# The third score round and the attention product moved between the halves of K

### What does this kernel compute?

```python
# attention
qkv = x @ c_attn_w + c_attn_b
q, k, v = split(qkv)                        # 16 heads of 32
k = concat([cond @ uk_w.T + uk_b, k])       # 129 keys
v = concat([cond @ uv_w.T + uv_b, v])
scores = q @ k.T / sqrt(32); scores = where(kj <= qi + 1, scores, -10000) + mask
x = x + (softmax(scores) @ v) @ c_proj_w + c_proj_b
# modulated layer
w = scale * weight * cond[:, None, :]
w = w * rsqrt(sum(w * w, axis=2) + 1e-8)
E = x.reshape(b, 512, 128)
x = x + (w @ E).reshape(b, 128, 512)
```

### Which lines change?

TensorE in a middle step ran score rounds 1, 2 and 3 with 8 products of V behind each, K's first half, AV of both batches, K's second half, the two output projections, Q, and the modulated layer. It now runs round 1, 8 products of V, round 2, 16 products of V, K's first half, round 3, AV of batch 0, K's second half, AV of batch 1, and the rest as before. So that this fits in PSUM, K's second half goes to bank 3 of `att`, Q to banks 1 and 2 of `att`, and AV to the second banks of `A` and `B`. VectorE's order follows: it keeps V, and takes half of the row maxima of batch 1, before it copies the third round. GpSimd scales y of batch 1 before all of that batch's normalization, not after its first quarter. The last step keeps its order.

```diff
+        def k_columns(c):
+            return columns(A, c) if c < 2 else att[:, 3, 256 * (c - 2):256 * (c - 2) + 256]
+
+        def q_columns(c):
+            return columns(att[:, 1:3], c)
+
+        def av_bank(p, b):
+            if p.k >= PAIRS - 2:
+                return att[:, b, :]
+            return B[:, 1, :] if b else A[:, 1, :]
...
                 normalize(p, 0, range(NC))
                 if back:
                     scale_y(p.at(-1), 0)
-                if ahead:
-                    normalize(p, 1, range(0, 1))
                 if back and ahead:
                     scale_y(p.at(-1), 1)
-                normalize(p, 1, range(1 if ahead else 0, NC))
+                normalize(p, 1, range(NC))
...
                 row_max(p, 0, 0, 6)
                 keep_scores(p, 1)
                 row_max(p, 0, 6, H)
+                if not ahead:
+                    keep_scores(p, 2)
+                    row_max(p, 1, 0, H)
+                    return last_step(p)
+                row_max(p, 1, 0, 8)
+                keep_v(p, 0)
+                keep_v(p, 1)
                 keep_scores(p, 2)
-                row_max(p, 1, 0, H)
-                if not ahead:
-                    return last_step(p)
-                keep_v(p, 0)
+                row_max(p, 1, 8, H)
                 if back:
                     keep_aT_lo(p.at(-1), 0)
                 invert_sum(p, 0)
                 if back:
-                    keep_v(p, 1)
...
             def project_q(p, back):
                 for c in range(NC):
-                    if p.k > 1 and c % 2 == 0:
-                        pe.wait_ge(x1_done, p.at(-2).count(2, c // 2 + 1))
+                    if p.k == 1 and c == 0:
+                        pe.wait_ge(dn_step, 1)
                     w = slice(P * c, P * c + P)
-                    last = three_products(columns(B, c), [((w_hi[:, n, w], w_lo[:, n, w]), x_moving(p, n))
+                    last = three_products(q_columns(c), [((w_hi[:, n, w], w_lo[:, n, w]), x_moving(p, n))
...
-                    pe.wait_ge(qlo_done, p.count(2, b + 1))
+                    if p.k > 1:
+                        pe.wait_ge(x1_done, p.at(-2).count(2, b + 1))
...
-            def scores_and_v(p, back):
+            def score_round(p, r):
+                units = ROUNDS[r]
+                if r:
+                    pe.wait_ge(s_kept, p.count(8, units[0]))
+                for n in units:
+                    b, c, at = n // NC, n % NC, n - units[0]
+                    to = slice(KPAD * at, KPAD * at + KPAD)
+                    for m, (q, k) in enumerate(((q_hi, k_hi), (q_hi, k_lo), (q_lo, k_hi))):
+                        for j in range(HC):
+                            rows = slice(HD * j, HD * j + HD)
+                            last = nc.tensor.matmul(att[:, j, to], q[rows, c, b, :], k[rows, c, b, :],
+                                                    start=(m == 0), stop=(m == 2))
+                last.then_inc(s_done, 1)
+
+            def scores_and_v(p, plan):
 
                 v_steps = project_v(p)
                 pe.wait_ge(qlo_done, p.count(2, 2))
                 pe.wait_ge(klo_done, p.count(1, 1))
-                if not back:
+                if p.k == 0:
                     pe.wait_ge(k_zero, 2)
                 if p.k > 1:
                     pe.wait_ge(alo_done, p.at(-2).count(2, 2))
-                for r, units in enumerate(ROUNDS):
-                    if r:
-                        pe.wait_ge(s_kept, p.count(8, units[0]))
-                    for n in units:
-                        b, c, at = n // NC, n % NC, n - units[0]
-                        to = slice(KPAD * at, KPAD * at + KPAD)
-                        for m, (q, k) in enumerate(((q_hi, k_hi), (q_hi, k_lo), (q_lo, k_hi))):
-                            for j in range(HC):
-                                rows = slice(HD * j, HD * j + HD)
-                                last = nc.tensor.matmul(att[:, j, to], q[rows, c, b, :], k[rows, c, b, :],
-                                                        start=(m == 0), stop=(m == 2))
-                    last.then_inc(s_done, 1)
-                    for _ in range(8):
+                for r, products in enumerate(plan):
+                    score_round(p, r)
+                    for _ in range(products):
                         next(v_steps, None)
 
...
-                scores_and_v(p, back)
-                if not ahead:
-                    return last_step(p)
                 if not back:
+                    scores_and_v(p, (8, 8, 8))
                     image_rows()
                     demod_sums(p)
                     turn_image_rows()
-                if ahead:
                     project_k(p.at(1), 0)
+                    pe.wait_ge(unit_kept, 3)
+                    project_k(p.at(1), 1)
+                    project_q(p.at(1), back)
+                    return
+                if not ahead:
+                    scores_and_v(p, (8, 8, 8))
+                    return last_step(p)
+                scores_and_v(p, (8, 16))
+                project_k(p.at(1), 0)
+                score_round(p, 2)
+                attend(p.at(-1), 0)
                 pe.wait_ge(s_kept, p.count(8, 8))
-                if back:
-                    for b in range(2):
-                        attend(p.at(-1), b)
-                if not back:
-                    pe.wait_ge(unit_kept, 3)
-                if ahead:
-                    project_k(p.at(1), 1)
+                project_k(p.at(1), 1)
+                pe.wait_ge(v_kept, p.count(2, 2))
+                attend(p.at(-1), 1)
                 if p.k == 1:
                     pe.wait_ge(wp_lo_done, 2)
                     pe.wait_ge(l_lo_done, 2)
                 for b in range(2):
-                    pe.wait_ge(v_kept, p.count(2, b + 1))
-                    if back:
-                        project_out(p.at(-1), b)
-                if ahead:
-                    project_q(p.at(1), back)
-                    pe.wait_ge(klo_done, p.at(1).count(1, 1))
-                if not back:
-                    pe.wait_ge(dn_step, 1)
-                if back and p.at(1).k < LAST.k:
+                    project_out(p.at(-1), b)
+                project_q(p.at(1), back)
+                pe.wait_ge(klo_done, p.at(1).count(1, 1))
+                if p.at(1).k < LAST.k:
                     modulated(p.at(-1), A)
```

More of the change, by code:

```diff
@@ L430, in keep_q_hi @@
                 for c in range(2 * half, 2 * half + 2):
-                    last = nc.scalar.activation(qc_hi[:, c, :], columns(B, c), ACT.Identity, bias=qbias[:, c:c + 1])
+                    last = nc.scalar.activation(qc_hi[:, c, :], q_columns(c), ACT.Identity, bias=qbias[:, c:c + 1])
                 last.then_inc(qhi_done, 1)
@@ L438, in keep_k_hi @@
                     nc.scalar.activation(k_hi[:, c, :, 0:P],
-                                         columns(A, c).rearrange("p (b t) -> p b t", b=2), ACT.Identity,
+                                         k_columns(c).rearrange("p (b t) -> p b t", b=2), ACT.Identity,
                                          bias=kbias[:, c:c + 1])
@@ L542, in keep_aT_hi @@
                 for c in range(NC):
-                    last = nc.scalar.activation(aT_hi[:, b, c, :], att[:, b, P * c:P * c + P], ACT.Identity,
+                    last = nc.scalar.activation(aT_hi[:, b, c, :], av_bank(p, b)[:, P * c:P * c + P], ACT.Identity,
                                                 bias=vimgT[:, p.batch() + b, c:c + 1])
@@ L580, in keep_k_lo @@
                     nc.vector.scalar_tensor_tensor(
-                        out=k_lo[:, c, :, 0:P], in0=columns(A, c).rearrange("p (b t) -> p b t", b=2),
+                        out=k_lo[:, c, :, 0:P], in0=k_columns(c).rearrange("p (b t) -> p b t", b=2),
                         scalar=kbias[:, c:c + 1], in1=k_hi[:, c, :, 0:P].bitcast(F32), op0=ALU.add, op1=ALU.subtract)
@@ L592, in keep_q_lo @@
                     last = nc.vector.scalar_tensor_tensor(
-                        out=qc_lo[:, c, :], in0=columns(B, c), scalar=qbias[:, c:c + 1],
+                        out=qc_lo[:, c, :], in0=q_columns(c), scalar=qbias[:, c:c + 1],
                         in1=qc_hi[:, c, :].bitcast(F32), op0=ALU.add, op1=ALU.subtract)
@@ L679, in keep_aT_lo @@
                     last = nc.vector.scalar_tensor_tensor(
-                        out=aT_lo[:, b, c, :], in0=att[:, b, P * c:P * c + P],
+                        out=aT_lo[:, b, c, :], in0=av_bank(p, b)[:, P * c:P * c + P],
                         scalar=vimgT[:, p.batch() + b, c:c + 1], in1=aT_hi[:, b, c, :].bitcast(F32),
@@ L849, in project_k @@
                     if p.k == c == 0:
-                        three_products(columns(A, c), products[0:2], final=False)
+                        three_products(k_columns(c), products[0:2], final=False)
                         pe.wait_ge(w_lo_done, 2)
-                        three_products(columns(A, c), products[2:], first=False)
```

(5 more changed lines are left out.)

### What did one profiled run look like?

How to read it: one execution, slowest core, us unless ns; L and a number is a source line. 1 busy time by engine, 2 the same in 40 slices (tenths; PEclk the granted TensorE clock), 3 DMA queues, 4 the chain that set the end, 5 groups by cost and what they waited for, 6 DMA issues and landing times.

```text
span 2225.5 us, 60738 instructions
## 1 busy us (share of the span) xinstructions
PE 2200.8 (99%) x22636; PEld 1974.9 (89%) x22636; DVE 1894.3 (85%) x6738; ACT 1284.4 (58%) x5404; POOL 1061.3 (48%) x849
## 2 busy tenths in 40 slices
PE   7999999999999999999999999999999999999998
PEld 6898888989988988989889889889898998898897
DVE  6888888888888888888888888888888888888886
ACT  6475565564654755655646546556556465465563
POOL 2554544534545545445445355454454453454543
PEclk9899999999999999999999999999999999999999
DMA  5766666667566666676676666666666766766653
GB/s 204 206 181 187 202 185 195 193 181 209 178 191 199 181 187 205 180 195 198 182 202 183 186 200 181 188 204 179 195 198 182 202 185 184 200 182 187 203 170 96
DMA packets 165815, 419.71 MB, mean 189 GB/s; under 512 B 15632, under 2 KB 32784, under 8 KB 149008
## 3 DMA queue, kind: packets, MB, share of 16 engines
q1 hardware_dynamic: 165520, 415.83, 64.0%
HBM read 249.83 MB, written 165.94 MB: 187 GB/s over the span
## 4 chain that ended last, share of the span: by engine, by line
PE 95%; DVE 2%; DMA 1%; issue 1%; POOL 0%; ACT 0%; SPq 0%; POOLq 0%; DVEq 0%
PE B L875 17%; PE A L832 11%; PE B L834 11%; PE B L832 11%; PE B L833 11%; PE A L834 10%; PE A L833 10%; PE att L899 9%; PE att L915 5%; DMA p_blocks<-pB 1%; DMA pT<-p_blocks 1%; DVE S L615 1%; DVE S L625 1%; DMA S<-in_wqkv 0%; POOL S L365 0%
## 5 line engine op out<-in xcount | busy, mean ns | idle before, releaser
L448 ACT ACTIVATE S<-S,nmax 128x129 f32<-128x129 f32 x2048 | 795.7, 404 | 790.0 <-DVE nmax L632 790.0
L365 POOL TENSOR_TENSOR S<-S,rz 128x512 f32<-128x512 f32 x512 | 557.9, 1115 | 1098.5 <-DVE rz L636 1098.5
L625 DVE CUSTOM_DVE_ANT_0 S<-S,maskb 128x129 f32<-128x129 f32 x2048 | 455.0, 291 | 18.6
L448 ACT ACTIVATION_READ_ACCUMULATOR S<-S,nmax 128x1 f32 x2048 | 412.4, 201 | 0.0
L615 DVE TENSOR_TENSOR S<-att,causal_scale 128x1032 f32<-128x1032 f32 (+2 forms) x256 | 309.1, 1229 | 10.4 <-issue 1.9
L832 PE MATMUL A<-xT_hi,w_hi 128*128 128x256 f32 x1024 | 292.9, 286 | 1.0 <-DVE w_lo L574 0.8
L832 PE MATMUL B<-xT_hi,w_hi 128*128 128x256 f32 x1024 | 286.5, 280 | 4.1 <-DVE v L601 4.1
L643 DVE STREAM_TRANSPOSE pB<-S 128x2048 f32<-128x2048 f32 x126 | 290.0, 2301 | 0.4 <-POOL S L365 0.4
L834 PE MATMUL B<-xT_hi,w_lo 128*128 128x256 f32 x1024 | 287.1, 280 | 0.0
L833 PE MATMUL B<-xT_lo,w_hi 128*128 128x256 f32 x1024 | 286.3, 280 | 0.0
L833 PE MATMUL A<-xT_lo,w_hi 128*128 128x256 f32 x1024 | 285.9, 279 | 0.0
(11 more groups left out here) (102 smaller groups left out, 5279.8 us busy)
## 6 DMA issues: line engine op xcount, KB each, us to landing
p_blocks<-pB SPq DMA_DIRECT2D x126, 1024.0 KB, 4.9
pT<-p_blocks SPq DMA_DIRECT2D x504, 256.0 KB, 5.2
xT<-in_xt SPq DMA_DIRECT2D x64, 512.0 KB, 4.8
xin<-in_x SPq DMA_DIRECT2D x64, 512.0 KB, 6.2
vrow<-v_rows SPq DMA_DIRECT2D x64, 512.0 KB, 3.9
out<-xb SPq DMA_DIRECT2D x63, 512.0 KB, 6.7
maskb<-in_mask SPq DMA_DIRECT2D x64, 128.0 KB, 6.6
S<-in_wqkv SPq DMA_DIRECT2D x4, 512.0 KB, 8.0
```

The source lines that it names most:

```text
L365: nc.gpsimd.tensor_tensor(s, s, rz[:, b, heads].unsqueeze(2).to_broadcast([P, HC, P]), ALU.mult).then_inc(norm_done, 1)
L448: last = nc.scalar.activation(S[b][:, h, :], S[b][:, h, :], ACT.Exp, bias=nmax[:, b, h:h + 1], accum_out=zsum[:, b, h:h + 1])
L625: last = nc.vector.tensor_tensor_reduce(out=S[b][:, h, :], in0=S[b][:, h, :], in1=maskb[:, p.slot, b, :], scale=1.0, scalar=LOWEST, op0=AL ...
```

### What were the times without the change?

| quantity | value |
|---|---|
| median time of 3 runs | 2227.8 us (2226.42 to 2230.56) |
| time of the profiled run | 2227.35 us |
| its span | 2225.5 us |
| TensorE matmul busy (PE) | 2200.8 us, 99% |
| VectorE busy (DVE) | 1894.3 us, 85% |
| ScalarE busy (ACT) | 1284.4 us, 58% |
| GpSimd busy (POOL) | 1061.3 us, 48% |
| DMA queue with the tensors, share of 16 engines | 64.0% |
| chain that ended last: PE / DVE / DMA | 95% / 2% / 1% |

### What was expected?

TensorE was taken to bound the kernel, at 33.96 us a step. New waits of 0.65 and about 1.0 us, 1.65 us in some 61 steps, add 100 us, less a little for overlap: 2325 us, range 2268 to 2350.

### Did it help?

Slower: a run takes 3.3% more time than it did.

The changed kernel takes 2301.6 us (median of 4 runs, 2299.5 to 2303.4) against 2229.2 us for the kernel before in the same comparison (4 runs). The ratio is 1.0332 with a 95% interval of 1.032 to 1.0344: 72 us slower, about 1.2 us in each of the 62 middle steps. The prediction of 2325 us (2268 to 2350) had the direction and the range.

A forecast was written before the change was run, and what follows sets the result against it.

The forecast's parts named there:

- The chain over ScalarE: From AV of batch 1 through ScalarE's exponentials and copies to y's last low part: the modulated product waits about 1.0 us.
- The wait for the copied scores: K's second half overwrites bank 3, so it waits for VectorE's copy of the third score round: TensorE idles about 0.65 us.
- the sum of the waits: Both TensorE waits together: 1.65 us in each of some 61 steps, 100 us, less a little where starts overlap better.
- TensorE's own work: No matmul removed, added or shortened, four blocks of small-tile matmuls per step before and after: nothing to gain on TensorE.
- Earlier scaling of y doesn't help: GpSimd's earlier scaling of y gains nothing for the modulated product's wait, as ScalarE reaches y late anyhow.
- The rival, no wait at all and 2221 us: Both waits vanish through earlier copies, and shorter switching on TensorE gives back 0.1 us a step: 2221 us; faster 0.05.
- its second part: On TensorE, shorter switching between 32-row scores and AV, now adjacent, gives back 0.1 us a step.

### Why was the prediction right?

**What it said.** TensorE sets the time in every middle step; the change removes no matmul and can only add waits. Two would appear: K's second half on VectorE's copy of the third score round, about 0.65 us, and the modulated product on a chain over ScalarE that now starts with AV of batch 1, about 1.0 us. In all 1.65 us over 61 steps, 2325 us.

**The main cause.** AV of batch 1 was moved behind K's second half. That does two things. It takes 0.94 us of work away from between the third score round and K's second half, which overwrites that round's bank and so has to wait for VectorE's 1.24 us copy of it. And it lets ScalarE reach the copy of that AV before the AV exists: ScalarE sits idle 1.45 us, though batch 1's exponentials could run, and all 16 of them (6.2 us), then the copies and splits of K and y, come after. With AV of batch 1 alone put back ahead of K's second half and all the rest left as changed, the kernel took 2230.6 us instead of 2301.6, and the ratio to the kernel before fell from 1.0332 to 1.0017. That is 95% of the loss.

**The chain over ScalarE was the larger part, and shown by itself.** With three exponentials of batch 1 put ahead of that copy, no edit on TensorE, the kernel took 2260.1 us: 41 us came back. I had reckoned a wait of 1.0 us (0.3 to the copy, 11.9 of chain, less 11.3 of cover, which is 0.9). It was 0.72 by the starts of the matmuls: the output projection followed AV at 1104.45 and ScalarE began its copy at 1104.59, 0.14 us later where I had put 0.3, and the chain from there took 11.80 us (to 1116.39), not 11.9. TensorE's cover was 11.36 (1104.45 to 1115.81), near the 11.3 reckoned; 0.14 + 11.80 + 0.14 - 11.36 is 0.72. A wait that is the small difference of two times of some 11 to 12 us moves by a quarter when each end moves by 0.1 us.

The Trainium skill, page "PSUM — Partial Sum Buffer", section "Engine vs sequencer instructions", calls ScalarE's and VectorE's queues "strict FIFO". The trace agrees: the maxima of batch 1 were ready at 1102.6, the copy ahead of its exponentials started at 1104.59, and none of them ran in between.

**The wait for the copied scores was real, and smaller than forecast.** I had said 0.65 us, and it was 0.47 by the starts, 0.40 as the list counts it. VectorE began its copy 0.19 us after the round gave way to AV of batch 0 (1099.04 to 1099.23), where I had put 0.35; the copy took 1.23 as reckoned; the way back to TensorE, which I had left out, took 0.06; and AV of batch 0 covered 1.01 and not 0.94: 0.19 + 1.23 + 0.06 - 1.01 is 0.47. With the third score round and AV of batch 0 moved up by 12 products of K, the wait vanished and 23 us came back. With this edit and the three exponentials together 68 us came back, about the sum of 41 and 23.

**The term that was mis-sized** is the sum of the waits, 1.65 us a step. They measured 0.47 + 0.73 = 1.20 us, and a middle step is 1.23 us longer (35.21 against 33.98). So 0.45 us a step were too much in the waits, 27 us over 61 steps; 3 us had been taken off the sum beforehand, and the remaining 24 are the distance from 2325 to 2301.6. That the two come out equal is partly luck, as the kernel before and the filling of the pipeline also moved by 1 or 2 us.

**TensorE's own work** was taken as unchanged, and in sum it was: apart from the waits a step is 0.03 us longer. This is a balance of two effects. V in two pieces instead of three takes 5.89 us instead of 6.10. AV in two separate blocks takes 2.02 instead of 1.90, and the output projections, now right behind a block of AV, 5.70 instead of 5.60; the rest is K's second half (2.98 against 2.93) and the modulated product (5.71 against 5.74).

**"Earlier scaling of y doesn't help"** stands as far as the waits go: with GpSimd's old order alone put back, both waits kept their length (33.8 and 24.8 us in all) and the kernel took 2306.1 us, 4.6 us more, with overlapping intervals. The reason given, that ScalarE reaches y late anyhow, holds for batch 0 only. With the old order ScalarE waited 0.82 us for y of batch 1; what made this harmless was VectorE, which was busy with the low parts of K until 1118.2 while y's high part was there at 1117.9.

**The rival, no wait at all and 2221 us,** fell for the change as it is. With AV of batch 1 back in its place the steps took 33.98 us, the same as before, so the third round between K's halves and the new banks cost nothing in sum. But its second part was sound in kind: fewer changes between small-tile products (scores, AV) and full 128x128 ones do give time back, 0.21 us a step there and not 0.1. The gain came from V running in two pieces, not from scores and AV being adjacent: AV starts 0.21 us after the last scores, as it does after a product of K. It did not show in the time, since the modulated product still waited 0.15 us and then took 0.05 us longer itself. Taking this wait away as well should be worth up to 0.2 us a step, some 12 us; that is an estimate from these rows, and no run tried it. Of the 5.1 us by which the spans of the profiled executions differ, 3.4 come from a lower granted clock in the last step and 1.6 from the start.

### What carries over to other kernels?

Where one engine has no idle time, a new order of its work can only be judged by what it makes the others wait for. For every block that moves, list who consumes it and what stands behind that consumer in its program: here ScalarE was 56% busy, and a copy it reached 1.45 us early cost TensorE 0.7 us in each step, twelve microseconds later. When a buffer is overwritten right after it is copied out, count the work between the last write and the overwrite against the copy's length plus the way to it and back (here 1.01 us of AV against 0.19 + 1.23 + 0.06). If a producer has to move, move its consumer's place in the other engines too: three exponentials put ahead of the copy gave back more than half of the loss. And a wait that is missing from a list may only be too short for it: look at the starts of the rows as well.

### What did the runs show of the hardware?

The idle time that the list of waits gives for TensorE understates what a wait costs, since a matmul's row lasts to the end of its pipeline (0.28 us for a 256-column product where one starts every 0.12 us). The wait on y is 0.56 us in its row and 0.72 by the starts, and removing 34.3 us of it from the list gave 41 us. With AV of batch 1 put back, the list has no such wait at all, and the starts still show 0.15 us in nearly every step.

A block of small-tile products (32x128 for scores, 128x32 for AV) between full ones (128x128) cost TensorE about 0.2 us. In the changed kernel 0.21 us pass from the last product of K (1103.23) to the first of AV (1103.44), where products of K start every 0.12 us, and 0.34 us from the first output product to the second (1104.45 to 1104.79), where 0.23 is the rule. In sums of a step: V in two pieces instead of three took 5.89 us instead of 6.10.

VectorE's subtraction of y's parts (128x512) took 1.40 us while GpSimd was normalizing, and 0.68 us later in the same step of the changed kernel:

```profile
1112.45 1.40 DVE L583 TENSOR_TENSOR yx_lo<-yx,yx_hi 128x512 fp32r<-128x512 f32 x1 [0.27 <-ACT yx_hi L464]
...
1115.70 0.68 DVE L583 TENSOR_TENSOR yx_lo<-yx,yx_hi 128x512 fp32r<-128x512 f32 x1
```

GpSimd's own row around it, normalizing batch 1:

```profile
1112.26 5.02 POOL L376 TENSOR_TENSOR S<-S,rz 128x512 f32<-128x512 f32 x4
```

The four normalizations took 5.02 us here and 4.04 for batch 0, where no such subtraction ran. Both of VectorE's rows fall into GpSimd's 5.02 us, so which of them pays depends on how the instructions meet. The Trainium skill, page "SBUF — State Buffer", section "Who interferes with whom", says that a VectorE instruction with two SBUF inputs contends with a GpSimd instruction that reads SBUF; these rows agree with it in that both engines' instructions grew. In the changed kernel it did not set the end, as it was over at 1113.85 and the split of K behind it waited for ScalarE until 1113.97.

The modulated product, the same 48 matmuls, had no constant pace at a granted clock of 1.00. Before, it took 5.74 us in nearly every step. In the changed kernel it took 5.61 us in 31 steps and 5.82 in 29, mostly by turns, 5.71 on average. The runs in which it had to wait show these two lengths, and with three exponentials moved ahead of the copy, where it did not wait, it took 5.74 again. No run isolates what that comes from; a single step of such a trace can mislead by 0.1 us.
